# Local attention: masks added in PSUM by VectorE instead of by matmuls

## Time and profile before

| | |
|---|---|
| time, median of 3 runs | 5404.16 us (5402.29 to 5417.35) |
| the profiled execution | 5410.94 us, span 5409.1 us |
| granted TensorE clock, mean over the span | 0.905 |
| PE busy | 4707.7 us (87%) |
| DVE busy | 2364.0 us (44%) |
| ACT busy | 2647.3 us (49%) |
| POOL busy | 2503.6 us (46%) |
| first and last start of a score-bank instruction | 3652.9 us, 5082.3 us |

### The profile page before, as it was taken

One profiled execution on the slowest core, in us unless ns is written; L12 is line 12 of the kernel. 1 busy time (PEld: TensorE's weight loads), 2 busy tenths in 40 slices (PEclk: granted clock), 3 DMA queues, 4 the chain that ended last, 5 costly groups with the idle time before them and its releaser, 6 DMA issues. The chain is left out here.

```text
span 5409.1 us, 94456 instructions
## 1 busy us (share of the span) xinstructions
PE 4707.7 (87%) x34818; PEld 3010.7 (56%) x34882; DVE 2364.0 (44%) x6201; ACT 2647.3 (49%) x4158; POOL 2503.6 (46%) x2153
## 2 busy tenths in 40 slices
PE   7978798984449999999999999959999798999799
PEld 4555443552215666666666666637777345777544
DVE  2323354235744444444444444216555224555322
ACT  3423000222328888888888888715555112555311
POOL 0012100333418989999988999932221222222232
PEclk8867688996759999999999999979999899999899
DMA  1111111123340321111122111051110212110221
GB/s 59 43 46 45 60 35 62 57 70 119 128 64 6 35 24 22 22 22 21 22 33 29 22 22 22 2 166 31 31 31 19 66 47 60 31 31 28 64 62 50
DMA packets 301707, 244.57 MB, mean 45 GB/s; under 512 B 104937, under 2 KB 284937, under 8 KB 297993
## 3 DMA queue, kind: packets, MB, share of 16 engines
q1 hardware_dynamic: 301320, 239.38, 18.6%
HBM read 162.24 MB, written 76.68 MB: 44 GB/s over the span
## 5 line engine op out<-in xcount | busy, mean ns | idle before, releaser
L1448 POOL TENSOR_TENSOR mla_low<-mla_prob 128x896 bf16<-128x896 f32 (+2 forms) x1152 | 1699.5, 1504 | 219.1 <-ACT mla_prob L1554 196.1
L1554 ACT ACTIVATE mla_prob<-mla_scores 128x1024 f32<-128x1024 f32 (+2 forms) x1152 | 1094.3, 955 | 274.8 <-PE mla_scores L1625 219.1
L1465 DVE CUSTOM_DVE_ANT_0 mla_larger<-mla_mx,mla_above 128x512 f32<-128x512 f32 (+1 forms) x1152 | 718.3, 632 | 868.5 <-PE mla_mx L1588 789.4
L1647 PE MATMUL mla_op<-mla_vs,mla_prob 128*128 128x49 bf16 x7104 | 659.7, 187 | 52.3 <-DMA mla_kd<-kd_d 26.2
L1544 ACT ACTIVATE mla_above<-mla_md 128x512 f32<-128x512 f32 x1024 | 611.5, 597 | 152.5 <-PE mla_md L1578 62.8
L1625 PE MATMUL mla_scores<-mla_qs,mla_ks 99*128 99x512 bf16 (+3 forms) x2304 | 677.5, 369 | 6.5 <-ACT mla_prob L1554 6.0
L1649 PE MATMUL mla_op<-mla_vs,mla_low 128*128 128x49 bf16 x7104 | 649.2, 185 | 0.0
L1647 PEld LDWEIGHTS mla_op<-mla_vs,mla_prob 128*128 128x128 bf16 x7104 | 540.3, 98 | 164.2 <-POOL mla_low L1448 36.4
L1649 PEld LDWEIGHTS mla_op<-mla_vs,mla_low 128*128 128x128 bf16 x7104 | 471.9, 98 | 197.8 <-issue 4.3
L1978 POOL TENSOR_TENSOR win_rn<-win_ssm,win_half 128x16 f32<-128x16 f32 x64 | 186.3, 2911 | 829.5 <-DVE win_ssm L2003 829.5
L1588 PE MATMUL mla_mx<-mla_ks,mla_qs 96*128 96x512 bf16 (+1 forms) x1152 | 412.6, 377 | 61.7 <-DVE mla_mpart L1474 35.3
(11 more groups left out here) (271 smaller groups left out, 7454.8 us busy)
## 6 DMA issues: line engine op xcount, KB each, us to landing
qk_d<-latent_part SPq DMA_DIRECT2D x32, 384.0 KB, 2.7
mla_qs<-qk_d SPq DMA_DIRECT2D x96, 128.0 KB, 7.0
mla_ks<-qk_d SPq DMA_DIRECT2D x96, 128.0 KB, 6.9
ff_h<-mid_d SPq DMA_DIRECT2D x40, 256.0 KB, 3.5
ff_x<-mid_d SPq DMA_DIRECT2D x20, 512.0 KB, 5.2
win_tab<-in_tables SPq DMA_DIRECT2D x64, 128.0 KB, 2.2
mid_d<-win_y SPq DMA_DIRECT2D x64, 128.0 KB, 1.7
v_d<-latent_vpart SPq DMA_DIRECT2D x8, 784.0 KB, 4.1
```

What stands on the lines that cost most here:

```text
L1448: nc.gpsimd.tensor_tensor(low[:, n % RING, 0:w], x, high(x), ALU.subtract).then_inc(low_done, 1)
L1465: last = nc.vector.tensor_tensor_reduce(larger[:, at:at + w], mx[:, at:at + w], above[:, k % 2, at:at + w], 1.0, -3e38, ALU.add, ALU.max, ...
L1554: nc.scalar.activation(prob[:, n % RING, 0:width(n)], score_banks[n % 2][:, 0:width(n)], ACT.Exp, scale=float(HD1) ** -0.5).then_inc(p_don ...
L1647: nc.tensor.matmul(o, high(prob[:, n % RING, col + x:col + x + P]), vs[:, h % 2, k, :], start=n == first_of[c] and j == 0 and x == 0, stop ...
```

```diff
--- before.py
+++ after.py
@@ -1813,7 +1813,7 @@
         wqkv = f.sb("wqkv", [P, DC, 3 * INNER])
         wo = f.sb("wo", [P, KC, D])
         scales = f.sb("scales", [P, 4 * HD2])
-        mask = f.sb("mask", [P, 3, 2, 2 * P], BF16)
+        mask = f.sb("mask", [P, 3, 2 * P])
         half = f.sb("half", [P, 2 * H2])
         h = f.sb("h", [P, RING, D])
         x = f.sb("x", [P, RING, D])
@@ -1941,20 +1941,20 @@
 
         @block.gpsimd
         def _(pool):
-            nc.gpsimd.memset(mask[:, :, :, :], 0.0).then_inc(mask_made, 1)
+            nc.gpsimd.memset(mask[:, :, :], 0.0).then_inc(mask_made, 1)
             nc.gpsimd.memset(half[:, :], -0.5).then_inc(cleared, 1)
             nc.gpsimd.memset(v[:, :, :, HD2:VW2], 1.0).then_inc(cleared, 1)
             pool.wait_ge(mask_made, 1)
 
-            nc.gpsimd.memset(mask[:, 2, :, P:2 * P], -1e30).then_inc(mask_made, 1)
+            nc.gpsimd.memset(mask[:, 2, P:2 * P], -1e30).then_inc(mask_made, 1)
 
             for variant, before in ((0, 0), (1, P)):
-                nc.gpsimd.affine_select(out=mask[:, variant, :, before:before + P], in_=mask[:, variant, :, before:before + P],
-                                        compare_op=ALU.is_ge, fill=-1e30, base=0, pattern=[[0, 2], [1, P]],
+                nc.gpsimd.affine_select(out=mask[:, variant, before:before + P], in_=mask[:, variant, before:before + P],
+                                        compare_op=ALU.is_ge, fill=-1e30, base=0, pattern=[[1, P]],
                                         channel_multiplier=-1).then_inc(mask_made, 1)
             for variant, now in ((0, P), (1, 0), (2, 0)):
-                nc.gpsimd.affine_select(out=mask[:, variant, :, now:now + P], in_=mask[:, variant, :, now:now + P],
-                                        compare_op=ALU.is_ge, fill=-1e30, base=0, pattern=[[0, 2], [-1, P]],
+                nc.gpsimd.affine_select(out=mask[:, variant, now:now + P], in_=mask[:, variant, now:now + P],
+                                        compare_op=ALU.is_ge, fill=-1e30, base=0, pattern=[[-1, P]],
                                         channel_multiplier=1).then_inc(mask_made, 1)
             pool.wait_ge(cleared, 2)
             pool.wait_ge(weights, 48)
@@ -1983,6 +1983,7 @@
 
         @block.vector
         def _(dve):
+            dve.wait_ge(mask_made, 7)
             nc.vector.memset(v[:, RING - 1, :, 0:HD2], 0.0).then_inc(cleared_v, 1)
             nc.vector.memset(kT[:, :, RING - 1, :], 0.0).then_inc(cleared_v, 1)
 
@@ -2051,13 +2052,16 @@
                 dve.wait_ge(s_done[g], t + 1)
                 if t:
                     dve.wait_ge(bias_done[g], t)
-                nc.vector.tensor_reduce(peak[:, g, :], sc[:, 2 * g:2 * g + 2, :].rearrange("p b (j k) -> p (b j) k", j=2),
-                                        AX.X, ALU.max).then_inc(peak_done[g], 1)
+                variant = 2 if t == 0 else 1 if t % RING == 0 else 0
+                for k in range(HG):
+                    scores = sc[:, 2 * g + k // 2, 2 * P * (k % 2):2 * P * (k % 2) + 2 * P]
+                    nc.vector.tensor_tensor_reduce(scores, scores, mask[:, variant, :], 1.0, -3e38, ALU.add, ALU.max,
+                                                   peak[:, g, k:k + 1]).then_inc(peak_done[g], 1)
 
             def set_bias(t, g):
                 if not live(t):
                     return
-                dve.wait_ge(peak_done[g], t + 1)
+                dve.wait_ge(peak_done[g], HG * t + HG)
                 if g == 0:
                     dve.wait_ge(rq_done, t + 1)
                 nc.vector.scalar_tensor_tensor(bias[:, g, :].rearrange("p (e j) -> p e j", e=2), peak[:, g, :].rearrange("p (e j) -> p e j", e=2),
@@ -2241,16 +2245,12 @@
                 if t:
                     pe.wait_ge(o_done[g], t)
                 lo, hi = pair(t)
-                variant = 2 if t == 0 else 1 if t % RING == 0 else 0
-                for e in range(2):
-                    nc.tensor.matmul(sc[:, 2 * g + e, :], identb[:, :], mask[:, variant, :, :].rearrange("p j k -> p (j k)"),
-                                     start=True, stop=False)
                 for j in range(2):
                     for e in range(2):
                         a = 2 * g + j
                         side = slice(HD2 * e, HD2 * e + HD2)
                         last = nc.tensor.matmul(sc[:, 2 * g + e, 2 * P * j:2 * P * j + 2 * P], qT[side, t % 2, a, :],
-                                                kT[side, a, lo:hi + 1:hi - lo, :], start=False, stop=j == 1)
+                                                kT[side, a, lo:hi + 1:hi - lo, :], start=True, stop=True)
                 last.then_inc(s_done[g], 1)
 
             def turn_prob(t, g):
```

## The result

| | before | after |
|---|---|---|
| median | 5410.76 us (4 runs, 5402.29 to 5417.83) | 5355.78 us (4 runs, 5345.56 to 5359.27) |
| span of the profiled execution | 5409.1 us | 5343.8 us |
| stretch with both attention stages, first score-bank start to last one | 3652.9 to 5082.3: 1429.4 us | 3642.1 to 5016.8: 1374.7 us |
| one tile in the loop | 17.07 us | 16.21 us |

The ratio is 0.9902, with a 95% interval of 0.9885 to 0.9920: the kernel is 55.0 us faster. The median of before carries one run more than the table at the head.

A forecast was written before the change was run, and what follows sets the result against it. The prediction took TensorE as the bound in the attention stage; 5404 - 61 us for the removed mask matmuls + a few us of new waits = 5345 us, range 5332 to 5372 us.

The forecast's parts named there:

- TensorE is the bound in the stage: In the local attention stage TensorE sets the pace: busy 24.95 of 25.00 us, VectorE 13.17; one tile takes 17.07 us.
- A pair of mask matmuls: Each pair removed from TensorE saves 0.43 to 0.53 us, 0.86 to 1.06 us a tile, 55 to 68 us over 64 tiles.
- The peaks get 0.8 us longer per group: On VectorE four fused operations take 2.0 us against 1.22 us of the reduction, 1.6 us more per tile.
- The idle time that I set against it: VectorE has some 6 us idle per tile in the attention loop, against 1.6 us of added work.
- hidden by slack: Longer VectorE peaks leave over a microsecond before group 0's exponents are needed, about 0.6 us for the previous tile's division.
- A few us of new waits: Nearly the whole saving stays; new waits add only a few us to the kernel's time.
- The other way out: Longer VectorE peaks delay division and key norms; TensorE waits about 1.5 us a tile: about 5440 us; slower had chance 0.04.

## Why the prediction was right

The forecast was 5345 us in a range of 5332 to 5372 us, faster. The kernel took 5355.78 us against 5410.76 us, ratio 0.9902 (0.9885 to 0.9920). **The main cause: TensorE sets the pace of the local attention, and four 512-column mask matmuls per tile held it for 0.86 us. With them gone the tile takes 16.21 instead of 17.07 us, and 64 tiles x 0.86 us are 55.0 us, all of the gain: the stretch with both attention stages is 54.7 us shorter, the median 55.0 us (43 to 62 us by the interval).**

- *TensorE is the bound in the stage.* Held. It is busy 17.02 of 17.07 us per tile before and 16.21 of 16.21 us after, and over both stages its waits for the division stayed at 5.0 us (4.9 us before). With the mask matmuls put back beside the new VectorE work, the tile took 17.07 us again and the kernel 5403.55 us, ratio to before 1.0004 (0.9984 to 1.0023).
- *A pair of mask matmuls is worth 0.43 to 0.53 us; I took 0.95 us per tile.* The mechanism was right, the size a little high: 0.43 us per pair, 0.86 per tile, the low end of what I gave. I had read the pair's price as the distance from the first mask matmul to the first score matmul, 0.53 us. Of that 0.10 us stays: from the start of the transposes ahead it is 0.96 us to the scores with masks between and 0.53 us without, while with masks these started 0.43 us behind the transposes (3996.05 - 3995.62). So 0.10 us goes with the step to the score matmuls, whether masks or transposes come ahead of them; that a start-up of their weights is the reason is a guess that no run tested. The right reading is the difference of one and the same distance in the two kernels, or the columns: 2 x 512 columns at 2.4 GHz are 0.427 us. With mask matmuls half as wide and as many, the tile took 16.65 us, 0.42 us less than before, which is half of the gain: the price is in the columns, not in the instructions. The Trainium skill, "TensorE: Matmul & The Clock Gate", in the section "Wait — 56ns, not 53.3ns?", gives 215.7 ns from start to start for back-to-back matmuls of 512 columns at full clock, which makes an estimate of 0.431 us for two; the trace agrees, with 0.43 us.
- *The peaks get 0.8 us longer per group, 1.6 us per tile.* Too much: 0.42 us per group (1.64 against 1.22 us), and 0.92 us of busy time per tile. I had added the 418 ns of the operation and the 83 ns of its accumulator read. In the trace the next operation starts together with the read of the last one, and the four start 0.35 to 0.39 us apart. The idle time that I set against it, some 6 us per tile, was too low as well: VectorE was busy 10.11 of 17.07 us, so 7.0 us were free.
- *That is hidden by slack: over a microsecond for the exponents of group 0, about 0.6 us for the division of the outputs.* Held, with one piece of the slack that I hadn't seen. The exponents of group 0 (the tile's first four heads) end 1.8 us before the transposes that need them start. The division, which stands behind the peaks in VectorE's queue, had waited 0.50 us for TensorE in the kernel before; the longer peaks filled that wait (0.09 us is left), and the division still ends 0.50 us before the load of its transposes, as before (0.51 us). With the 0.8 us per group that I had forecast, part of that 0.50 us would have gone too. With one plain reduction per group in place of the fused operations, and no mask, the tile took 16.20 us and the kernel 5352.62 us, ratio to before 0.9908 (0.9876 to 0.9941): the same as with the fused operations.
- *A few us of new waits.* There were none; 0.86 us per tile came through whole.
- *The other way out: VectorE is queued so late that TensorE waits 1.5 us per tile.* It didn't happen, but the place was right. With each fused operation issued twice, so that a group's peaks took 1.67 us longer, the output transposes waited for the division, the tile took 16.95 us, 0.74 us more, and the kernel 5411.41 us, ratio to before 1.0022 (1.0003 to 1.0040): the gain gone, a part of it in the first and last tiles of the stages. So the room was real and small: of the 1.67 us some 0.9 us were still hidden, an estimate from 1.67 - 0.74.

The forecast's 5345 us lies 10.8 us under the measured median. Of this, 6.6 us is the median of before, which rose from 5404.16 to 5410.76 us with a further run; 4 us is the larger gain forecast, 59 against 55 us. That the peaks were forecast to grow by 0.8 us where they grew by 0.42 us cost the number nothing, since the slack hid them.

## What to carry to other kernels

Where TensorE was busy 17.0 of 17.1 us per tile and VectorE 10.1, moving a mask from bf16 matmuls to VectorE paid the columns of the matmuls: count columns over the granted clock, not the distance to the next matmul, part of which stayed. Then check for each consumer, in the order of the receiving engine's queue, when it must be through; free time in total is not enough, as the kernel with doubled peaks lost its gain with 3.0 of 16.95 us of VectorE still free. A wait that stands in that queue already, like the 0.50 us of the division, takes up longer work ahead of it without delaying anything. For operations in a row, use the distance between their starts rather than the sum of their durations. And look at the first and last tiles too: with the doubled peaks they made the stages longer than before, though the steady tile was shorter.

## What the runs showed of the hardware

- The fused add-and-max over 128x256 f32, in place in PSUM, shows 415 to 468 ns (median 464), and 141 ns for its accumulator read, but a run of four advances 0.38 us per head: 1.64 us for 128x1024, mask included, against 1.22 us for the plain reduction over the same data. Adding the mask on the way thus costs 0.42 us per group of four heads.
- In another stage, where the same read stands with an operation of up to 512 columns, it shows 83 ns; the shown duration of the read is no fixed price.
